# Graph network kernel: the table stores of a node tile placed inside the round of edge loads, and three buckets counted a round

## What was changed

SyncE's `store_node_rows` is split: inside the rounds of layers 0 and 1 the store of the B rows stands behind the loads of the round's first group, the store of the A rows behind those of its third group; both stood behind the fourth. VectorE counts a bucket at u = 1, 2 and 3 only, so the 49 buckets take 17 rounds of layer 0 where they took 13, and what follows the counting (marked by COUNTED) moves four rounds later.

```diff
--- before.py
+++ after.py
@@ -46,7 +46,7 @@
 HALF = GROUP // 2
 PARTS = 4
 ROUNDS = GROUPS // UNROLL
-COUNTED = -(-NB // UNROLL)
+COUNTED = -(-NB // (UNROLL - 1))
 PART_ROUNDS, PART_TILES, PART_STEPS = ROUNDS // PARTS, GROUPS * TILES // PARTS, STEPS // PARTS
 FULL_HALVES = PART_TILES // 2
 PART_HALVES = -(-(FULL_HALVES + NB) // (2 * SLOTS)) * 2 * SLOTS
@@ -451,12 +451,14 @@
                                      "(t p c) f -> p t (c f)", p=P, c=3),
                                  A3_slot(k, half).rearrange("p t c f -> p t (c f)")).then_inc(s_storeA[a], 16)
 
-            def store_node_rows(l, t):
-
-                n = l * NB + t
-                sp.wait_ge(N.bev, n + 1)
+            def store_B_rows(l, t):
+
+                sp.wait_ge(N.bev, l * NB + t + 1)
                 sp.dma_start(B_d[l + 1][node_tile(t), :], B_n).then_inc(N.storeB, 16)
-                sp.wait_ge(N.lo, n + 1)
+
+            def store_A_rows(l, t):
+
+                sp.wait_ge(N.lo, l * NB + t + 1)
                 sp.dma_start(A3_d[l + 1][bass.ds(t * P * 3, P * 3), :].rearrange("(p c) f -> p (c f)", c=3),
                              A3_n.rearrange("p c f -> p (c f)")).then_inc(N.storeA, 16)
 
@@ -466,10 +468,18 @@
                     sp.wait_ge(N.h, (LAYERS - 1) * NB + t)
                 sp.dma_start(x_n, xN[node_tile(t), :]).then_inc(N.x, 16)
 
-            def edge_loads(l, i):
+            def store_node_rows(l, t):
+                store_B_rows(l, t)
+                store_A_rows(l, t)
+
+            def edge_loads(l, i, stores=False):
                 for u in range(UNROLL):
                     load_window(l, i * UNROLL + u, u)
                     load_rel(i * UNROLL + u + 2, (u + 2) % UNROLL)
+                    if stores and u == 0:
+                        store_B_rows(l, i - BEHIND - 2)
+                    if stores and u == 2:
+                        store_A_rows(l, i - BEHIND - 2)
 
             def load_window(l, g, u):
                 c = l * GROUPS + g
@@ -540,8 +550,7 @@
                         if l < LAYERS - 1:
                             edge_loads(l, BEHIND + 1)
                             with sp.Fori(BEHIND + 2, ROUNDS, 1) as i:
-                                edge_loads(l, i)
-                                store_node_rows(l, i - BEHIND - 2)
+                                edge_loads(l, i, stores=True)
                             for t in range(LOOPED - 2, NB):
                                 store_node_rows(l, t)
                         else:
@@ -1825,8 +1834,9 @@
                         at = i * UNROLL + u
                         if at == 0:
                             bucket_of_source()
-                        if 1 <= at <= NB:
-                            count_bucket(at - 1)
+                        bucket = i * (UNROLL - 1) + u - 1
+                        if u > 0 and bucket < NB:
+                            count_bucket(bucket)
                         if COUNTED * UNROLL <= at < COUNTED * UNROLL + STEP:
                             count_earlier(at - COUNTED * UNROLL)
```

## What the kernel has to compute

```python
def conv(h, l):
    x_i = h[dst]
    x_j = h[src]
    m = mlp(jnp.concatenate([x_i, x_j - x_i], axis=1), phi_w1[l], phi_b1[l], phi_w2[l], phi_b2[l])
    agg = jax.ops.segment_sum(m, dst, num_segments=n) / deg
    return mlp(agg, psi_w1[l], psi_b1[l], psi_w2[l], psi_b2[l])
pr = x @ proj_w + proj_b
h = relu(conv(x, 0)) + pr
h = relu(conv(h, 1)) + h
return conv(h, 2)
```

## Baseline

| | before |
|---|---|
| time, median of 3 runs | 4712.81 us (4708.33 to 4713.27) |
| profiled execution, its own time | 4714.74 us |
| its span in the profile | 4713.0 us |
| PE busy | 3467.7 us (74%) |
| DVE busy | 2854.4 us (61%) |
| ACT busy | 1583.0 us (34%) |
| POOL busy | 3266.3 us (69%) |
| mean DMA rate | 160 GB/s |
| POOL L703, the gathers G<-B_table | x2496, 2391.0 us busy, mean 958 ns |

### Its profile

One profiled execution on the slowest core, in us unless ns is written; L12 is line 12 of the kernel. 1 busy time (PEld: TensorE's weight loads), 2 busy tenths in 40 slices (PEclk: granted clock), 3 DMA queues, 4 the chain that ended last, 5 costly groups with the idle time before them and its releaser, 6 DMA issues.

```text
span 4713.0 us, 99308 instructions
## 1 busy us (share of the span) xinstructions
PE 3467.7 (74%) x23379; PEld 2916.6 (62%) x23379; DVE 2854.4 (61%) x7761; ACT 1583.0 (34%) x2582; POOL 3266.3 (69%) x3415
## 2 busy tenths in 40 slices
PE   6666777777677777777667667677589888888874
PEld 4666666676566666666556666666455566666663
DVE  5676665555456666666445544545544577777777
ACT  3222322222222332223222222222265555556502
POOL 6766777777577777777577777777467777777700
PEclk8878888878788888888888888888855799999997
DMA  7766777777577777777455555555333566667661
GB/s 256 166 162 166 180 184 181 185 174 182 131 176 183 184 184 183 183 182 179 134 147 145 146 147 147 146 146 147 110 90 93 140 170 167 171 164 175 165 164 54
DMA packets 730468, 752.60 MB, mean 160 GB/s; under 512 B 123684, under 2 KB 631997, under 8 KB 730259
## 3 DMA queue, kind: packets, MB, share of 16 engines
q0 software_dynamic: 146432, 382.32, 30.0%
q1 hardware_dynamic: 474066, 315.98, 28.2%
q10 hardware_dynamic: 109888, 53.39, 4.0%
HBM read 584.33 MB, written 166.98 MB: 159 GB/s over the span
## 4 chain that ended last, share of the span: by engine, by line
POOL 27%; issue 25%; DMA 15%; DVE 12%; PE 11%; DVEq 4%; SPq 3%; ACT 2%; POOLq 0%; ACTq 0%
POOL G L703 22%; DMA G<-B_table,idx 6%; DMA A_table<-node_w 5%; POOL sorted_messages L706 5%; DMA sorted_messages<-G,idx 3%; PE PO L1014 3%; PE PX L1209 2%; PE PX L1261 1%; DVE M L1975 1%; PE PT L1272 1%; DVE M L1640 1%; DVE hotT L1603 1%; SPq L478 1%; DVEq L1982 1%; DVEq L1616 1%
## 5 line engine op out<-in xcount | busy, mean ns | idle before, releaser
L703 POOL DMA_INDIRECT G<-B_table,idx x2496 | 2391.0, 958 | 872.1 <-issue 730.4
L1014 PE MATMUL PO<-hot,M 128*128 128x126 f32 x9984 | 1516.1, 315 | 398.4 <-ACT M L831 395.0
L1014 PEld LDWEIGHTS PO<-hot,M 128*128 128x128 f32 x9984 | 1431.3, 228 | 481.2 <-ACT M L831 419.0
L1640 DVE TENSOR_TENSOR M<-PX,G 128x1024 f32<-128x1024 f32 x624 | 763.4, 1223 | 747.6 <-DMA G<-B_table,idx 581.0
L831 ACT ACTIVATE M<-M 128x1024 f32<-128x1024 f32 x624 | 659.7, 1057 | 1567.8 <-DVE M L1640 1540.7
L706 POOL DMA_INDIRECT sorted_messages<-G,idx x832 | 809.0, 972 | 271.3 <-issue 210.9
L1034 PE MATMUL PX<-A,hotT 126*128 126x256 bf16 x2496 | 421.7, 296 | 229.5 <-DVE M L1640 204.8
L1272 PE MATMUL PT<-M,hT 128*128 128x128 f32 x2496 | 366.3, 293 | 104.8 <-DVE agg L1991 71.1
L1034 PEld LDWEIGHTS PX<-A,hotT 126*128 126x128 bf16 x2496 | 250.2, 106 | 309.1 <-issue 173.4
L1272 PEld LDWEIGHTS PT<-M,hT 128*128 128x128 f32 x2496 | 315.9, 199 | 153.1 <-issue 71.4
L1622 DVE TENSOR_TENSOR agg<-agg,PO 128x84 f32 (+1 forms) x624 | 158.8, 254 | 273.6 <-issue 160.7
(11 more groups left out here) (210 smaller groups left out, 3727.5 us busy)
## 6 DMA issues: line engine op xcount, KB each, us to landing
rel<-relative_targets SPq DMA_DIRECT2D x834, 126.0 KB
hT<-sorted_messages SPq DMA_DIRECT2D x312, 258.0 KB
sorted_messages<-inv ACTq DMA_DIRECT2D x404, 129.0 KB
G<-B_table,idx POOLq DMA_INDIRECT x2496
A<-A_table SPq DMA_DIRECT2D x624, 63.0 KB
A_table<-node_w SPq DMA_DIRECT2D x98, 192.0 KB, 4.1
sorted_messages<-G,idx POOLq DMA_INDIRECT x832
B_table<-node_w SPq DMA_DIRECT2D x98, 128.0 KB, 4.1
```

Of the source, the lines that this page charges most:

```text
L703: pool.indirect_dma_start(out=G[:, u, j * H:(j + 1) * H], out_offset=None, in_=B_d[l][:, :], in_offset=at).then_inc(s_G[u], 16)
L1014: mm = pe.matmul(PO[:, s, h * WIN3:(h + 1) * WIN3].rearrange("p (r w) -> p r w", r=3), M[:, s, j * H + h * P:j * H + (h + 1) * P], hot[:, ...
L1640: dve.tensor_tensor(out=M[:, u % 2, :], in0=PX[:, 0:2, :].rearrange("p b f -> p (b f)"), in1=G[:, u, :], op=ALU.add).then_inc(s_add, 1)
```

## Expected

GpSimd's gathers, at layer 2's 1.258 us each, were taken as the floor. Of 20, 9 and 18 us lost above it, 15, 4 and 9 come back, 28 us in all: 4685 us, range 4664 to 4704 us.

## Timing with the edit

New time over old: 0.9911, so faster.

| | before | after |
|---|---|---|
| time, median of 4 runs each, measured together | 4711.43 us (4708.33 to 4713.27) | 4671.93 us (4667.95 to 4672.66) |
| ratio | | 0.9911, 95% interval 0.9899 to 0.9924 |
| profiled execution, its own time | 4714.74 us | 4672.66 us |
| its span in the profile | 4713.0 us | 4670.8 us |
| PE busy | 3467.7 us | 3454.1 us |

A forecast was written before the change was run, and what follows sets the result against it.

The forecast's parts named there:

- GpSimd's gathers are the floor, and only the distance to it can be won: All three layers: GpSimd's gathers set the pace; layer 2's 1.258 us each is the floor neither part can lower.
- Both rows are ready where the stores now stand, so SyncE gains no wait: SyncE's moved stores: B rows leave three groups earlier, A rows one; both are ready, so no SyncE wait is added.
- VectorE's wait of 2.8 us a round for the B store vanishes, ScalarE's of 6.9 us shrinks by about 5 us: Store waits each round: VectorE's 2.8 us should vanish, ScalarE's 6.9 us shrink by a group, about 5 us.
- Taking a bucket out of u = 0 wins much of the counting stretch: Layer 0 counting on VectorE: moving a bucket of about 1.4 us from u = 0 spreads unchanged work over 17 rounds.
- The prediction's way to a slower kernel: Stores delay window loads and four more counting rounds each lose 2.4 us, 10 us in all: 4720 us; slower at 0.04.
- Sum: of the 20 us lost between 200 and 368 us 15 come back, of the 9 us up to 468 us 4, and of 18 us in the later rounds of layers 0 and 1 9, 28 us in all: Lost gather time in layers 0 and 1: 15, 4 and 9 us return, 28 us in all, giving 4685 us.
- four groups of buffers hide most of the waits: Store waits of ScalarE and VectorE: buffers hide most from GpSimd, so they return only as its lost gathers.
- charge layer 1 with the same loss: Steady rounds of layers 0 and 1, 1,400 us: two gathers lost per 200 us, estimated as 14 gathers or 18 us.

## Review

### Why the prediction was right, and where its parts were off

The main cause of the 39.5 us: VectorE no longer stands about 3 us at the head of each round of layer 0 waiting for the stores of the tile before. With the move of the stores alone the kernel took 0.9921 of the time before (0.9904 to 0.9939), with the new counting alone 0.9991 (0.9981 to 1.0), with both 0.9911 (0.9899 to 0.9924); that the counting adds anything to the stores is not shown. In the trace, layer 0 from first to last gather fell from 1092.6 to 1048.0 us.

- **GpSimd's gathers are the floor, and only the distance to it can be won.** Right. Layer 2 has the same pace in both kernels (1042.7 and 1040.8 us for 832 gathers), and a counting round of layer 0 went from about 23.5 us to layer 2's 20.1 us.
- **Both rows are ready where the stores now stand, so SyncE gains no wait.** Right. Inside the rounds SyncE's only listed wait is the one for hotT in both kernels, 349.7 us before and 338.4 us after from 436 to 1100 us.
- **VectorE's wait of 2.8 us a round for the B store vanishes, ScalarE's of 6.9 us shrinks by about 5 us.** Right in kind: the first left the list, the second is 2.6 us a round in layer 1 (95.3 us over 36) where it was 7.0 us (250.5 over 36), 4.3 us less. What the prediction did not see is that either wait alone holds VectorE. With the B store alone put back at the end of the round nothing was gained (ratio 0.9997), though ScalarE's wait had shrunk; with the A store alone put back half was left (0.9954), because VectorE then waited 2.55 us a tile for ScalarE's part of the A rows instead. Both stores one group earlier, side by side, gave 0.992, so their distance from each other is nothing. A store of B rows landed about 3.9 us after its issue in the traced round before (1606.78 to 1610.70 us), which one group covers. The Trainium skill, DMA: Bandwidth & Descriptors, section "Anatomy of one DMA — SWDGE (gpsimd) path", puts most of the fixed cost of about 2 us of a DMA that GpSimd issues in the receipt from the target memory, which comes before the semaphore. These stores are issued by SyncE; here too the landing takes much longer than the 0.38 us of issue, but no run splits it.
- **Taking a bucket out of u = 0 wins much of the counting stretch.** This step failed in its share of the credit. A bucket was priced at four counts of 0.36 us, 1.4 us; it is 0.29 us from one to the next and then 0.83 us until VectorE goes on, 2.0 us. Taking one out brought a round of 23.5 us to about 21.5 us (21.1 to 22.0 us in the trace of the new counting alone), still over the floor, for 17 rounds instead of 13; taking out the wait of 3 us and more brings it to the floor at once. Four buckets a round with the stores moved ran layer 0 in 1047.4 us, no worse than three. The prediction's way to a slower kernel, four extra counting rounds that each lose 2.4 us, did not come, for the same reason.
- **Sum: of the 20 us lost between 200 and 368 us 15 come back, of the 9 us up to 468 us 4, and of 18 us in the later rounds of layers 0 and 1 9, 28 us in all.** Direction and range held (4664 to 4704 us), the size was 39.5 us. In the same stretches of the trace 17 more gathers were issued (135 for 118), 21 us at 1.258 us each, and 7 more (79 for 72), 9 us. By rounds it is the same: the first 20 rounds of layer 0 gave 30.4 us, against the 19 predicted for the two stretches; the rest of layer 0 gave 14.2 us and layer 1 gave 1.9, against 9 for both. That four groups of buffers hide most of the waits was right: an estimate of 3 us for each of the 47 tiles made in the rounds of layer 0 is 141 us, and 44.6 us came back. What was too careful was to let only a part of the lost gathers come back: before, layer 0 took 49.9 us longer than layer 2, after the change 7.2 us. It was also wrong to charge layer 1 with the same loss. Its rounds are longer than layer 2's because a part of the gather instructions is longer there, as the gathers' line after the change shows for 1300 to 2100 us (layer 1) and 2400 to 3200 us (layer 2), with the mean in ns behind the busy us: 966 less 948 ns times 832 is 15.0 us, the whole of 1055.8 less 1040.8 us. When 3.4 us of work a round were put on VectorE in place of the wait, layer 0 grew by 36.7 us and layer 1 by nothing.

```profile
L712 POOL DMA_INDIRECT G<-B_table,idx x630 | 608.4, 966 | 191.9 <-issue 180.1 <-DVE idx L1637 11.9
```
```profile
L712 POOL DMA_INDIRECT G<-B_table,idx x639 | 605.8, 948 | 194.7 <-issue 185.2 <-DVE idx L1637 7.3 <-DVE M L1649 2.1
```

- **Not in the sum:** 6.7 us were given back in the pauses between the layers, 2.9 and 3.8 us. Both are TensorE's clock for the greater part. Before, VectorE waited 1.46 us at the end of layer 0 until the last gather landed, and TensorE idled 1.00 us for it; after, VectorE waits 5.04 us and TensorE idles 4.70 us. The windows of the last products of layer 0 (length us, PE, PEld, DVE, ACT and POOL busy, PEclk, DMA share, GB/s), before and then after:

```profile
1182.00:1188.00 6.00, 4.67 (x42) 4.33 (x41) 2.90 (x8) 1.64 (x3) 0.00 (x0) 1.00 0.24 76
```
```profile
1136.00:1144.00 8.00, 5.61 (x24) 5.08 (x24) 2.70 (x7) 1.64 (x3) 0.00 (x0) 0.57 0.06 17
```

The granted clock was 0.57 where it was 1.00, near the lower of its two levels (1.2 of 2.4 GHz), and the 16 products PO<-hot,M took 3.62 us where they took 1.95; the products from the end of the idle stretch to the last of the layer took 5.61 us where they took 3.01. The Trainium skill, TensorE: Matmul & The Clock Gate, Part 1 (The HAM clock gate), has an engine that idled long enough run its next work at 1.2 GHz before it is let back to 2.4; the trace agrees (4.70 us of idling, then 0.50 from 1138 to 1142 us and 1.00 from 1144 to 1146 us). The second pause has the same look: from its first product behind the last gather to its last, TensorE took 18.4 us before and 22.1 us after, with single groups of products at 1.22 us where they took 0.71. But with the stores moved alone that stretch took 18.4 us too and the pause 29.0 us as before, so this part is not shown to be a consequence of the change.

### What to carry to other kernels

A store out of a single buffer is a wait for the next writer, and what counts is when it lands (here about 4 us after its issue): put it one stage ahead of the next write, as soon as its data is there. When two engines write two such buffers and one reads both, move both stores; here moving one alone gave nothing or half. Before pricing a wait, look whether its engine also waits for the bottleneck in that stage: in layer 1 VectorE did, and 3 us a round there were worth nothing; in layer 0 it did not as long as it counted, and little behind that, and there the change gave 44.6 us in 52 rounds. Even there only the part of the wait that stands above the bottleneck's pace counts, by the estimate above about 1 us of the 3 a round.

### What the runs showed of the hardware that was not expected

- A count over 208 elements with an accumulator is listed as 0.36 us plus 0.08 us, yet four follow each other every 0.29 us, and the next instruction that waits for them starts 0.83 us after the last. The listed durations overlap and do not show that tail; here the price is read from start to start.
- The gather instruction is 0.946 us in the median in every layer after the change, but longer in a part of its executions: 89 of 832 over 1 us in layer 1, 12 in layer 2. From 1300 to 2100 us 60% of the long ones overlap VectorE's one-hot comparison at L1744, against 15% of all gathers. But 72% overlap the accumulation at L1631 that follows soon behind it, against 23% of all, and that instruction has one of its two inputs in PSUM; 26% of the gathers that overlap L1631 and not L1744 are long. In layer 2, where L1631 runs without the comparison, 4 of the 152 gathers that overlap it from 2400 to 3200 us are. The Trainium skill, SBUF — State Buffer, section "Who interferes with whom", says that a VectorE instruction with two SBUF inputs contends with a GpSimd instruction that reads SBUF; L1744 has two such inputs, so the trace is in keeping with it as to L1744, but the overlaps do not single it out and no run here took the comparison away. The longer gathers of layer 1 are worth up to 15 us in all.
